# Tokens normalised in rows and turned on the chip, W2 chunks placed one by one

## The chip, the cores and the metric

The kernel runs on the 8 cores of one Trainium2 chip. Each core takes the same instructions with its own input, and the cores do not talk to each other. The metric is the device time in microseconds of the slowest core. Each core has TensorE (matrix products into PSUM), VectorE, ScalarE, GpSimd and SyncE, which here issues the transfers. The profile calls them PE, DVE, ACT, POOL and SP.

## What is computed

One layer over 4 sequences of 2048 tokens with 512 channels. The normalised tokens feed an attention of the RWKV kind and a gated feed-forward network, and both are added to the input. Cut to what matters:

```
xn = layernorm(x)                                  # over the 512 channels, no weights
shifted = xn one token later
xr, xk, xv = mu_q * xn + (1 - mu_q) * shifted      # three mixes
r, k, v = xr @ Wr.T, xk @ Wk.T, xv @ Wv.T
att = (sigmoid(r) * wkv_scan(k, v, w, u)) @ Wo.T   # scan along the tokens, one state a channel
hidden = fwht(silu(xn @ W1.T) * (xn @ W3.T))       # 2048 hidden, Walsh-Hadamard transform
out = x + att + hidden @ W2.T
```

## The kernel before, in words

Each core owns 1024 tokens of one sequence and needs the 1024 tokens before them for the state of the scan, so it works on 4 groups of 512 tokens (`PREV_GROUPS` = 2 previous ones, then its own two). All products are made in float32r with the operands split into a high and a low part: high by high, high by low, low by high, three matmuls of 512 columns (`three`, L630 to L634). ScalarE makes the high parts; a subtraction on another engine makes the low parts.

The kernel has three stages. The **first stage** makes k and v of all groups and r of the own groups: ten rounds of four *units* (`UNITS` = 40). A unit is one 128-channel slice of a mix against one slice of a weight, 12 matmuls into four PSUM banks. For each unit ScalarE scales the shifted tokens into bank 0 or 1 (`mix_first`), VectorE adds the scaled tokens (`mix_whole`), ScalarE copies the high part into one of four `mix` buffers (`mix_high`), and VectorE subtracts for the low part (`mix_low`). So the mixes run at most `AHEAD` = 4 units ahead of TensorE. When a round ends, ScalarE copies its four banks away (`evacuate`). The six banks left over from the mixes go round among their users by `ROTATION`.

The Walsh-Hadamard transform is moved onto W2 in the same stage. W2 comes in 8 chunks of 128 x 1024. For each chunk ScalarE makes the high part (`chunk_hi`), GpSimd the low part of chunks 0 to 2 (`first_chunk_lo`, L560) and VectorE that of chunks 3 to 7 (`chunk_lo`, L1010). TensorE multiplies it with the 128 x 128 Hadamard matrix in four matmuls (`chunk_round`), ScalarE copies half of the result (`copy_odd`), VectorE adds and subtracts (`fold`, L1020), and GpSimd does three more stages of two instructions (`butterflies`, L572 and L573). SyncE stores the chunk. There are two buffers for the chunks (`CHUNK_BUF`); the place of buffer 1 is later that of `one`, into which ScalarE copies the first bank of the second stage (`copy`, L863). That copy waits until all eight chunks are stored. The list `ROUNDS` says where the chunks stand between the rounds: chunk 0 is before unit 0, the others before units 4, 12, 16, 20, 24, 28 and 32.

The tokens are loaded twice. Their rows (`load_rows`) serve the statistics (`token_stats`, L995). The transposed tokens (`x_t`, `load_columns`, 1 MB a group) are what is normalised. `spread_tokens` (L643) multiplies mean and inverse root by an identity, so that they stand along the columns of two banks in every partition, and `normalise` (L1031, L1035) subtracts and multiplies, eight VectorE instructions of 128 x 512 a group. The inverse root is one GpSimd instruction (`inverse_root`, L530).

The order of each engine is written out by hand. In the head, SyncE issues the first rows, `had`, the columns of group 0, the small loads `vec` and `on`, W2 chunk 0 and the four slices of Wk, then rows 1, chunk 1 and columns 1. GpSimd does `inverse_root(0)`, chunk 0, the four Wk slices, chunk 1, two Wv slices and then `inverse_root(1)`.

The **second stage**, the up projection, makes seven pieces for each pair of 128 hidden rows from sums of weights that GpSimd makes (`pair_sums`) and whose low parts it makes too (`weight_lo`, L535). For pair 0 GpSimd's order is: sums, the low part of unit 0 (for pieces 1 and 2), the butterflies of chunk 7, the low parts of units 3, 1 and 2. Piece 6, the third, needs unit 1 and the two banks that L863 frees. The **third stage** is the down projection. These two stages are not touched by the change.

## Time and profile before

| | us |
|---|---|
| three runs | 484.23, 466.44, 483.26 |
| the profiled execution | 466.76 |
| its span on the slowest core (core 1) | 465.0 |
| TensorE busy | 406.1 (87%) |
| VectorE busy | 376.9 (81%) |
| GpSimd busy | 297.6 (64%) |
| ScalarE busy | 251.6 (54%) |
| mean granted TensorE clock, cores 0 to 7 | 0.952 to 0.985 |

The spans of the eight cores are 461.1 to 465.0 us. The span is the time from the first to the last instruction. A matmul shows a length longer than its turn, since it overlaps with the next one; its turn is read from the starts. Idle time of an engine matters only where the chain to the end runs through it.

### The profile page before, as it was taken

The page shows a single profiled execution, that of the slowest core. Times are in us where ns is not written, and L with a number is a line of the kernel's source. Part 1 is how long each engine was busy: PE and PEld are TensorE (multiplying, and loading weights), DVE is VectorE, ACT ScalarE, POOL GpSimd, SP SyncE. Part 2 cuts the span into 40 slices and gives each one's busy share as a digit, 9 for nine tenths or more (in the row PEclk, how much of TensorE's full clock was granted, in tenths as well). Part 3 has the DMA queues.
Part 4 walks back from the last instruction along what each step waited for, and adds up shares of the span by engine and source line. Part 5 has one row for each costly group of instructions (what it writes and reads, how often), then busy time and mean ns, then how long its engine had stood idle before and what let it go on. Part 6 is the DMA issues. An engine that isn't in the chain of part 4 may idle for free.

```text
span 465.0 us, 5335 instructions; the slowest of 8 cores (461.1 to 465.0 us)
## 1 busy us (share of the span) xinstructions
PE 406.1 (87%) x1728; PEld 328.5 (71%) x1728; DVE 376.9 (81%) x456; ACT 251.6 (54%) x412; POOL 297.6 (64%) x231
## 2 busy tenths in 40 slices
PE   2152989997979999599998999999999999898997
PEld 2032868875758878487887888788778887676785
DVE  3382595869898999577999986989799899999924
ACT  1252546755467585488458558647843926172210
POOL 1144477782618989997996999999733372566210
PEclk9995899999779999799999999999999999999999
DMA  7965149137121120623325053141869923331004
GB/s 183 285 204 197 47 98 264 45 91 178 45 49 58 36 45 0 137 54 128 90 90 180 3 182 121 62 166 37 273 182 252 300 81 135 135 113 47 1 1 180
DMA packets 40859, 55.54 MB, mean 119 GB/s; under 512 B 19072, under 2 KB 19200, under 8 KB 40832
## 3 DMA queue, kind: packets, MB, share of 16 engines
q1 hardware_dynamic: 40832, 55.20, 40.6%
q8 instruction: 14, 0.23, 0.2%
q14 instruction: 13, 0.11, 0.1%
HBM read 40.51 MB, written 14.68 MB: 119 GB/s over the span
## 4 chain that ended last, share of the span: by engine, by line
PE 32%; POOL 23%; DVE 22%; ACT 10%; issue 8%; DMA 4%; SPq 1%; ACTq 0%; POOLq 0%; DVEq 0%
PE banks L632 10%; PE banks L633 10%; PE banks L634 10%; POOL w_unit L535 7%; POOL w_sums L548 3%; DMA w_a<-w_chunks 3%; POOL w_sums L549 3%; POOL w_sums L551 3%; POOL w_sums L553 2%; DVE z L1151 2%; DVE banks L1041 2%; DVE mix L1047 2%; DVE hs L1205 2%; DVE stats L995 2%; ACT e L844 1%
## 5 line engine op out<-in xcount | busy, mean ns | idle before, releaser
L632 PE MATMUL banks<-mix,w_kvr 128*128 128x512 f32 x160 | 66.8, 417 | 9.2 <-ACT kvr L773 4.4
L535 POOL TENSOR_TENSOR w_down<-raw,w_down 128x512 fp32r<-128x512 f32 x20 | 32.8, 1640 | 61.0 <-ACT w_down L806 61.0
L632 PE MATMUL banks<-w_down,hs 128*128 128x512 f32 x160 | 63.4, 396 | 4.6 <-issue 4.0
L633 PE MATMUL banks<-mix,w_kvr 128*128 128x512 f32 x160 | 65.5, 409 | 0.0
L634 PE MATMUL banks<-mix,w_kvr 128*128 128x512 f32 x160 | 65.2, 407 | 0.0
L634 PE MATMUL banks<-w_down,hs 128*128 128x512 f32 x160 | 62.7, 392 | 0.0
L633 PE MATMUL banks<-w_down,hs 128*128 128x512 f32 x160 | 62.4, 390 | 0.0
L764 ACT ACTIVATE mix<-banks 128x512 fp32r<-128x512 f32 x40 | 24.1, 602 | 53.2 <-PE banks L634 37.6
L535 POOL TENSOR_TENSOR w_unit<-w_sums,w_unit 128x512 fp32r<-128x512 f32 x32 | 45.5, 1448 | 9.5 <-ACT w_unit L806 9.5
L1047 DVE TENSOR_TENSOR mix<-banks,mix 128x512 fp32r<-128x512 f32 x40 | 27.4, 684 | 26.8 <-ACT mix L764 26.8
L632 PEld LDWEIGHTS banks<-mix,w_kvr 128*128 128x128 f32 x160 | 32.0, 200 | 18.7 <-issue 4.3
L632 PE MATMUL banks<-x_sums,w_unit 128*128 128x512 f32 x96 | 38.6, 402 | 5.7 <-ACT one L863 5.6
L632 PEld LDWEIGHTS banks<-w_down,hs 128*128 128x128 f32 x160 | 30.1, 188 | 13.4 <-issue 7.4
L634 PE MATMUL banks<-x_sums,w_unit 128*128 128x512 f32 x96 | 38.1, 397 | 0.0
L633 PE MATMUL banks<-x_sums,w_unit 128*128 128x512 f32 x96 | 38.1, 397 | 0.0
L632 PE MATMUL banks<-x_straight,w_unit 128*128 128x512 f32 x96 | 37.3, 389 | 0.0
L633 PE MATMUL banks<-x_straight,w_unit 128*128 128x512 f32 x96 | 37.3, 389 | 0.0
L634 PE MATMUL banks<-x_straight,w_unit 128*128 128x512 f32 x96 | 37.3, 389 | 0.0
L634 PEld LDWEIGHTS banks<-mix,w_kvr 128*128 128x128 f32 x160 | 32.0, 200 | 7.2
L633 PEld LDWEIGHTS banks<-mix,w_kvr 128*128 128x128 f32 x160 | 32.2, 201 | 6.6
L634 PEld LDWEIGHTS banks<-w_down,hs 128*128 128x128 f32 x160 | 30.0, 188 | 6.8
L633 PEld LDWEIGHTS banks<-w_down,hs 128*128 128x128 f32 x160 | 30.1, 188 | 6.4
(125 smaller groups left out, 1048.7 us busy)
## 6 DMA issues: line engine op xcount, KB each, us to landing
raw<-units_w SPq DMA_DIRECT2D x32, 256.0 KB, 3.4
hid<-hidden_late SPq DMA_DIRECT2D x16, 512.0 KB, 5.0
w_a<-w_chunks SPq DMA_DIRECT2D x8, 512.0 KB, 3.8
w_turned<-w_c SPq DMA_DIRECT2D x8, 512.0 KB, 4.0
hidden_late<-one SPq DMA_DIRECT2D x16, 256.0 KB, 4.2
hidden_late<-hid_b SPq DMA_DIRECT2D x16, 256.0 KB, 3.8
raw<-w_turned SPq DMA_DIRECT2D x16, 256.0 KB, 3.7
raw<-units SPq DMA_DIRECT2D x12, 256.0 KB, 4.5
```

What stands on the lines that cost most here:

```text
L535: pool.tensor_tensor(to[:, 1, :], split_source(name), to[:, 0, :].bitcast(f32), ALU.subtract)\
L548: pool.tensor_tensor(to[:, 1, :], w3[:, near], w3[:, far], ALU.add).then_inc(sums_made, 1)
L549: pool.tensor_tensor(to[:, 2, :], w1[:, near], w3[:, near], ALU.subtract).then_inc(sums_made, 1)
L551: pool.tensor_tensor(to[:, 0, :], to[:, 1, :], w1[:, near], ALU.subtract).then_inc(sums_made, 1)
L553: pool.tensor_tensor(to[:, 3, :], w1[:, far], to[:, 0, :], ALU.subtract).then_inc(sums_made, 1)
L632: pe.matmul(to, a_hi, b_hi, start=first, stop=False, skip_group_check=True)
L633: pe.matmul(to, a_hi, b_lo, start=False, stop=False, skip_group_check=True)
L634: return pe.matmul(to, a_lo, b_hi, start=False, stop=last, skip_group_check=True)
L764: act.activation(mix[:, n % AHEAD, 0, :], bank[n % MIX_F], ACT.Copy).then_inc(mix_hi, 1)
L995: dve.bn_stats(stats[:, g, t, :], rows[:, g % 2, t, :]).then_inc(stats_made, 1)
L1041: dve.scalar_tensor_tensor(f, own_columns(g, kt), vec[:, q, kt:kt + 1], f, ALU.mult, ALU.add).then_inc(mix_full, 1)
L1047: dve.tensor_tensor(m[:, 1, :], bank[n % MIX_F], m[:, 0, :].bitcast(f32), ALU.subtract)\
```

## The change

The transposed input is gone. `normalise` works on the rows in place, one VectorE `tensor_scalar` for each 128 tokens (minus the mean, times the inverse root, both read per partition). `turn_tokens` multiplies each 128 x 128 block of the rows by an identity, which puts the turned block into a bank, 16 matmuls a group, and `copy_turned` moves the four banks to where the columns stood: on VectorE for groups 0 and 1, on ScalarE for groups 2 and 3. The six banks go round in pairs; a round takes two pairs, and the third one is free for turned tokens and chunks. `TURN_AT` and `W2_AT` give the unit before which each half group is turned and each chunk multiplied. All low parts of chunks are made on GpSimd, between stages 2 and 3 of the butterflies of the chunk before. The small loads, the identity and the Hadamard matrix are issued by ScalarE. Statistics of group 0 come in two halves. The chunk buffers are swapped, so that the copy into `one` waits for seven stores. The work on the state (`PREV_AT`, `EXP_AT`, `SUMS_AT`) and the inputs of the up projection are placed earlier.

```diff
-CHUNK_BUF = [c % 2 for c in range(W2_CHUNKS)]
+CHUNK_BUF = [(c + 1) % 2 for c in range(W2_CHUNKS)]
-ROUNDS = [("w2", 0), (0, K), ("w2", 1), (0, V), (1, K), ("w2", 2), (1, V), ("w2", 3), (2, K), ("w2", 4),
-          (2, V), ("w2", 5), (2, R), ("w2", 6), (3, K), ("w2", 7), (3, V), (3, R)]
+ROUNDS = [(0, K), (0, V), (1, K), (1, V), (2, K), (2, V), (2, R), (3, K), (3, V), (3, R)]
-ROTATION = (4, 5, 2, 3, 6, 7)
-TOK_AT = {1: 1, 2: 8, 3: 17}
+ROTATION = ((4, 5), (2, 3), (6, 7))
+TURN_AT = {(0, 0): 0, (0, 1): 0, (1, 0): 3, (1, 1): 5, (2, 0): 11, (2, 1): 13, (3, 0): 19, (3, 1): 23}
+W2_AT = (6, 9, 14, 17, 21, 25, 29, 33)
+VECTOR_COPIES = (0, 1)
...
-PREV_AT = (19, 21, 22, 23)
+CHUNK_HI_AT = (None, 6, 10, 14, 17, 21, 25, 29)
+PREV_AT = (12, 18, 19, 21)
+EXP_AT = (13, 20, 22, 24)
+SUMS_AT = (22, 23, 25, 26)
@@ sync
             for t in range(TT):
                 load_first_rows(t)
...
+            load_raw(0)
+            load_raw(1)
+            load_rows(1)
+            load_raw(2)
+            load_raw(3)
             load_w2(0)
+            load_raw(RAW_AT[V, 0])
+            load_raw(RAW_AT[V, 1])
             load_w2(1)
@@ gpsimd
-            inverse_root(0)
-            first_chunk_lo(0)
...
+            inverse_root(0, slice(0, 2))
+            inverse_root(0, slice(2, TT))
+            weight_lo((K, 0))
+            weight_lo((K, 1))
+            inverse_root(1)
+            weight_lo((K, 2))
+            weight_lo((K, 3))
+            chunk_lo(0)
             for kt in range(KT):
                 weight_lo((V, kt))
...
+            for c in range(W2_CHUNKS):
+                butterfly(c, 1)
+                butterfly(c, 2)
+                if c + 1 < W2_CHUNKS:
+                    chunk_lo(c + 1)
+                if c in (0, 2):
+                    inverse_root(2 + c // 2)
+                butterfly(c, 3)
+                if c == 2:
+                    for kt in range(KT):
+                        weight_lo((R, kt))
+                if c == W2_CHUNKS - 2:
+                    pair_sums(0)
+                    for i in range(2):
+                        weight_lo(("u", 0, i))
@@ tensor
+            def turn_tokens(g, half_):
+
+                for kt in (2 * half_, 2 * half_ + 1):
+                    b = BANKS["turn", (g, half_)][kt % 2]
+                    wait_bank(pe, b, ("turn", (g, half_)))
                     for t in range(TT):
...
+                        pe.wait_ge(rows_ready, TT * g + t + 1)
+                        last = pe.matmul(banks[:, b, t * P:(t + 1) * P], rows[:, g % 2, t, kt * P:(kt + 1) * P],
+                                         eye[:, :], start=True, stop=True)
+                    last.then_inc(turned, 1)
@@ scalar
-                        wait_w2_stored(act, W2_CHUNKS)
+                        wait_w2_stored(act, W2_CHUNKS - 1)
...
+            act.dma_start(eye[:, :], identity).then_inc(eye_loaded, 16)
+            act.dma_start(vec[:, :, :], vectors).then_inc(vec_loaded, 16)
+            act.dma_start(on[:, :], goes_on).then_inc(vec_loaded, 16)
+            act.dma_start(had[:, :], hadamard).then_inc(had_loaded, 16)
@@ vector
+            def normalise(g, t):
+                if g or t in (0, 2):
+                    dve.wait_ge(rstd_made, g + 2 if g else 1 + t // 2)
+                a = rows[:, g % 2, t, :]
+                dve.tensor_scalar(a, a, mean_var[:, g, t, 0:1], rstd[:, g, t:t + 1], ALU.subtract, ALU.mult)\
+                    .then_inc(rows_ready, 1)
+
+            def copy_turned(g, half_):
+                for kt in (2 * half_, 2 * half_ + 1):
+                    dve.wait_ge(turned, KT * g + kt + 1)
+                    dve.tensor_copy(own_columns(g, kt), bank[BANKS["turn", (g, half_)][kt % 2]])\
+                        .then_inc(xn_ready[g], 1)
...
+            copy_turned(0, 0)
             dve.wait_ge(vec_made, 3)
-            normalise(0, 0)
-            normalise(0, 1)
             mix_whole(0)
             mix_whole(1)
+            copy_turned(0, 1)
             mix_low(0)
-            normalise(0, 2)
             mix_low(1)
             mix_whole(2)
-            fold(0)
-            normalise(0, 3)
+            mix_whole(3)
+            token_stats(1, range(2))
             mix_low(2)
-            mix_whole(3)
-            token_stats(1, range(TT))
+            mix_low(3)
+            token_stats(1, range(2, TT))
             token_mean_var(1)
-            mix_low(3)
             mix_whole(4)
+            for t in range(TT):
+                normalise(1, t)
```

## Rows read from the trace of the kernel before

**Rows 1.** View of stretches; the line of columns stands first; the last stretch overlaps.

```profile
core 1: us, PE busy (x) PEld busy (x) DVE busy (x) ACT busy (x) POOL busy (x), PEclk, DMA share, GB/s
24.00:46.57 22.57, 9.65 (x33) 7.12 (x33) 13.42 (x26) 8.84 (x15) 10.68 (x8) 0.76 0.63 195
46.57:112.42 65.85, 62.84 (x284) 51.12 (x283) 49.66 (x85) 38.52 (x68) 43.44 (x33) 0.98 0.47 114
112.42:132.24 19.82, 13.52 (x47) 10.59 (x47) 18.06 (x23) 9.19 (x16) 9.44 (x6) 0.81 0.30 88
132.24:181.60 49.36, 48.40 (x200) 39.45 (x201) 46.97 (x56) 35.61 (x63) 37.17 (x26) 0.94 0.16 38
181.60:192.10 10.50, 5.79 (x27) 4.50 (x25) 6.58 (x3) 3.55 (x6) 10.42 (x8) 0.87 0.46 62
192.10:465.00 272.90, 262.14 (x1128) 212.21 (x1128) 234.88 (x246) 150.59 (x239) 182.77 (x146) 0.99 0.39 123
0.00:181.60 181.60, 138.16 (x576) 111.76 (x577) 135.42 (x208) 97.46 (x169) 104.43 (x79) 0.92 0.44 117
```

**Rows 2.** Timeline of TensorE: start, length; idle before it and who ended it.

```profile
24.03 0.77 PE L679 MATMUL banks<-w_parts,had_r 128*128 128x512 f32 x1 [11.04 <-POOL w_parts L560]
...
35.37 1.65 PE L643 MATMUL banks<-had,mean_rstd 128*128 128x128 f32 x8 [4.03 <-DVE mean_rstd L1002]
...
44.84 2.08 PE L643 MATMUL banks<-had,mean_rstd 128*128 128x128 f32 x8 [7.83 <-POOL mean_rstd L530]
...
115.31 0.80 PE L632 MATMUL banks<-mix,w_kvr 128*128 128x512 f32 x1 [2.88 <-DVE xt_own L1035]
...
132.24 0.77 PE L632 MATMUL banks<-mix,w_kvr 128*128 128x512 f32 x1 [3.42 <-ACT kvr L773]
...
192.09 0.77 PE L632 MATMUL banks<-x_sums,w_unit 128*128 128x512 f32 x1 [4.71 <-ACT one L863]
```

**Rows 3.** Timeline of TensorE: one spread, and the first matmul after two W2 chunks.

```profile
70.45 2.02 PE L643 MATMUL banks<-had,mean_rstd 128*128 128x128 f32 x16 [1.00 <-ACT kv_prev L773]
...
146.98 0.39 PE L632 MATMUL banks<-mix,w_kvr 128*128 128x512 f32 x1
...
158.78 0.39 PE L632 MATMUL banks<-mix,w_kvr 128*128 128x512 f32 x1
```

**Rows 4.** Timeline of all engines in the head, and two loads of the DMA view.

```profile
7.91 0.69 DVE L995 BATCH_NORM_STATS2 stats<-rows 128x6 f32<-128x512 f32 x1 [0.33 <-DMA rows<-x_rows]
...
18.01 0.21 ACT L889 ACTIVATE exp_w<-vec 128x4 f32<-128x4 f32 x1 [15.98 <-DMA on<-goes_on]
...
43.78 1.01 POOL L530 TENSOR_TENSOR mean_rstd<-var_eps,half 128x4 f32<-128x4 f32 x1
...
on<-goes_on SPq DMA_DIRECT2D x1, 0.5 KB, 13.6
```

**Rows 5.** Groups by form, GpSimd up to 192 us: weight, chunk, butterfly.

```profile
L535 POOL TENSOR_TENSOR w_kvr<-raw,w_kvr 128x512 fp32r<-128x512 f32 x12 | 15.2, 1295 | 8.7 <-ACT w_kvr L806 8.7
...
L560 POOL TENSOR_TENSOR w_parts<-w_a,w_parts 128x1024 fp32r<-128x1024 f32 x3 | 7.1, 2366 | 23.0 <-ACT w_parts L813 23.0
...
L572 POOL TENSOR_TENSOR w_a<-w_b 128x512 f32<-128x512 f32 x8 | 10.3, 1290 | 29.4 <-DVE w_b L1021 29.4
```

**Rows 6.** Timeline where POOL and DVE meet, and where the up projection starts.

```profile
126.59 2.31 DVE L1056 SCALAR_TENSOR_TENSOR kv_prev<-ramp,decay,kv_prev 128x1024 f32<-128x1024 f32 x1
...
127.78 2.25 POOL L573 TENSOR_TENSOR w_c<-w_b 128x512 f32<-128x512 f32 x1
...
189.40 4.97 POOL L535 TENSOR_TENSOR w_unit<-w_sums,w_unit 128x512 fp32r<-128x512 f32 x4
...
191.34 1.09 ACT L863 ACTIVATE one<-banks 128x512 f32<-128x512 f32 x2 [6.87 <-DMA w_turned<-w_c]
```

**Rows 7.** Groups by form, VectorE up to 192 us: normalising, chunk low part.

```profile
L1031 DVE TENSOR_TENSOR xt_own<-xt_own,banks 128x512 f32<-128x512 f32 x8 | 5.4, 681 | 0.0
...
L1010 DVE TENSOR_TENSOR w_parts<-w_a,w_parts 128x1024 fp32r<-128x1024 f32 x5 | 8.6, 1723 | 0.0
```

More of the change, by code:

```diff
@@ L246, in build @@
         rows_loaded = [None] + [sem(f"rows_loaded{g}") for g in range(1, GROUPS)]
-        xt_loaded = [sem(f"xt_loaded{g}") for g in range(GROUPS)]
         raw_loaded = [sem(f"raw_loaded{i}") for i in range(RAW)]
@@ L315, in wait_bank @@
                 if b in BANKS[before]:
[L316 to L317 removed]
+                    if before[0] == "turn":
+                        g, half_ = before[1]
+                        eng.wait_ge(xn_ready[g], 2 * (half_ + 1))
                     elif before[0] == "w2":
@@ L526, in _, with inverse_root @@
         def _(pool):
-            def inverse_root(g):
-                pool.wait_ge(var_made, g + 1)
+            def inverse_root(g, tiles=slice(0, TT)):
+                pool.wait_ge(var_made, g + 2 if g else 1 + (tiles.start > 0))
                 pool.wait_ge(const_made, 2)
-                pool.tensor_tensor(mean_rstd[:, g, 1, :], var_eps[:, g, :], half[:, :], ALU.pow).then_inc(rstd_made, 1)
+                pool.tensor_tensor(rstd[:, g, tiles], var_eps[:, g, tiles], half[:, tiles], ALU.pow)\
+                    .then_inc(rstd_made, 1)
             def weight_lo(name):
@@ L573, in butterfly @@
                 pool.tensor_tensor(second, a, b, ALU.subtract).then_inc(butterflied, 1)
-            def butterflies(c):
-                for stage in range(1, 4):
-                    butterfly(c, stage)
             def hidden_low(i, h):
@@ L634, in three @@
                 return pe.matmul(to, a_lo, b_hi, start=False, stop=last, skip_group_check=True)
-            def spread_tokens(g):
-                for a in range(2):
-                    pe.wait_ge(rstd_made if a else mean_copied, g + 1)
-                    if g:
-                        wait_bank(pe, BANKS["tok", g][a], ("tok", g))
-                    for t in range(TT):
-                        last = pe.matmul(banks[:, BANKS["tok", g][a], t * P:(t + 1) * P],
-                                         mean_rstd[:, g, a, t:t + 1].to_broadcast([P, P]), had[:, 1, :],
-                                         start=True, stop=True)
-                    last.then_inc(spread, 1)
@@ new lines, in mix_unit @@
+            def mix_unit(n):
+                i, _, q, kt = unit(n)
+                of = BANKS[ROUNDS[i]]
+                pe.wait_ge(split_lo, KT * q + kt + 1)
+                pe.wait_ge(mix_lo, n + 1)
+                w, a = w_kvr[:, KT * q + kt, :, :], mix[:, n % AHEAD, :, :]
+                for m in range(KT):
+                    if kt == 0:
+                        wait_bank(pe, of[m], ROUNDS[i])
+                    col = slice(m * P, (m + 1) * P)
+                    last = three(bank[of[m]], w[:, 0, col], w[:, 1, col], a[:, 0, :], a[:, 1, :],
+                                 kt == 0, kt == KT - 1)
+                    if kt == KT - 1:
+                        last.then_inc(bank_done, 1)
+                if kt < KT - 1:
+                    last.then_inc(unit_used, 1)
@@ L1248, in _ @@
-                if n == 5:
-                    dve.wait_ge(xn_ready, KT * PREV_GROUPS)
+                for (g, half_), at in TURN_AT.items():
+                    if n + 1 == at and g in VECTOR_COPIES:
+                        copy_turned(g, half_)
+                for g, at in ((2, 6), (3, 14)):
+                    if n in (at, at + 1):
+                        token_stats(g, (2 * (n - at), 2 * (n - at) + 1))
+                    if n == at + 1:
+                        token_mean_var(g)
+                    if n == at + 3:
+                        for t in range(TT):
+                            normalise(g, t)
```

321 lines of the change are left out of this document (120 added, 201 removed).

## The prediction

> **What bounds the kernel now.** I read the view of stretches first, then TensorE's timeline for what ends each idle time, then the groups and timelines of the engines that end them. The span splits at three points. From 192.1 us on, TensorE is busy 262.1 of 272.9 us [rows 1]; no line of that part is changed, so I carry the 272.9 us over. The first stage ends near 181.6 us, with pieces 1 and 2 behind it and then a wait of 4.71 us [rows 1, 2]. In the first 46.57 us TensorE does one unit and chunk 0; its waits there are ended by GpSimd and VectorE, 11.04, 4.03 and 7.83 us [rows 2].
>
> A matmul's turn at full clock: 52 of them lie between 146.98 and 158.78 us, 0.227 us each, so a unit is 2.72 us and a chunk 0.91 us [rows 3]. A spread (8 fp32 matmuls, 16 records) is 2.02 us at full clock, 0.253 us each; half a spread at 44.84 us took 2.08 us, 0.52 us each, which is the half clock [rows 2, 3]. The stretch from 46.57 to 181.6 us is 135.0 us: 39 units 106.1, 7 chunks 6.4, two spreads 4.0; 18.5 remain, which are waits (2.88 and 3.42 us, the rest near 1 us each) and the half clock after the long ones: its mean is 0.81 in the stretch from 112.4 to 132.2 us [rows 1, 2].
>
> **Head.** Before, vec and on stand behind 1 MB of columns in SyncE's queue: on took 13.6 us and released its readers at 18.01 us [rows 4]. Then Wk and chunk 0 go one after another through GpSimd (1.30 us a slice, 2.37 us a chunk [rows 5]), and inverse_root(1) stands behind chunk 1 and two Wv slices, until 43.78 us [rows 4]. The change takes 4 MB of columns and both chunks out of this chain. Step by step: the last rows of group 0 are there at 7.91 us and their statistics at 8.6 [rows 4]; aggregate, inverse root (1.01 us [rows 4]) and normalising end at 11.4. The 16 turning matmuls, partly started at 9.9, take 0.52 us each until the clock rises, so they end at 17 to 18.7. Copies, mix_first, mix_whole, mix_high and mix_low are 0.7 us each (681 ns for 512 elements [rows 7]); mix_low(0) is done and unit 0 starts at 18.6. Units 0 and 1 are then free to run, but GpSimd does Wk slice 2 only after inverse_root(1), and that waits for VectorE: mix_low(0) and (1), mix_whole(2), a round trip to ScalarE, mix_whole(3), two statistics, two mix_low, two statistics, in all about 8.5 us from 18.6, so 27. Inverse root and one slice (1.01 + 1.30): **unit 2 at 29.2 us**. Bounds: 26, if the turning runs at full clock (16 x 0.27 us less, of which 3 count); 36, if on takes its 13.6 us again and TensorE runs at half clock throughout. TensorE waits some 4 us before unit 2, so I charge the half clock again: 4.7 us at half clock before [rows 2], 2.3 us lost.
>
> The Trainium skill (DMA: Bandwidth & Descriptors, Queues, rings and completion order) says that SyncE and ScalarE each own a queue row and that a DMA engine goes round among rows with work. By that the small loads no longer stand behind the rows; the 13.6 us show the queueing, and nothing before shows the second row.
>
> **Middle.** From unit 2: 38 units 103.4, 8 chunks 7.3, turning of groups 1 to 3 is 48 x 0.253 = 12.1 us (the spreads that go are 2.0 us a group), together 122.8 us.
> VectorE loses 32 normalising instructions (32 x 0.68 = 21.8 us) and 5 low parts (8.6 us [rows 7]), and gets 16 row instructions and 8 copies. The trace has no large tensor_scalar; I take 0.68 us, the nearest row of that length; were it nothing, VectorE would have 10.9 us less, and the path the 2.7 us of group 0 at most. 135.4 - 30.4 + 16.3 - 0.7 = 120.6 us in 167: it is no longer full as it was from 112.4 to 132.2 (18.06 of 19.82 us [rows 1]), so the waits of 2.88 and 3.42 us and their half clock go. ScalarE gets 8 copies, 97.5 + 4.8 = 102 us, hidden beside TensorE.
>
> The Trainium skill (VectorE: DVE Perf Modes, The perf-mode tier table) gives an fp32 tensor_scalar in SBUF twice the rate of a tensor_tensor; an estimate by it is 0.4 us, which would take another 4 us off VectorE and nothing off the path.
>
> GpSimd gets the low parts of five more chunks, 5 x 2.37 = 11.8 us, to 116 us by the end of the stage, and they now stand in a chain with TensorE. From the start of chunk c: unit done, four matmuls 0.91, half copied 0.6, fold 1.4, with handovers 3.3 us; two butterfly stages 4 x 1.29 = 5.2 and the next low part 2.4 make **10.9 us until chunk c+1 can be multiplied**. TensorE has, between chunks, 0.9 + 3 x 2.72 = 9.1 us (0 to 1, 2 to 3), 11.8 us (4 to 5 has a turning more, 5 to 6, 6 to 7), and 13.8 us (3 to 4, with a turning; but there GpSimd has an inverse root, 1.0, and four Wr slices, 5.2, on top of a backlog). That gives waits of 1.8 (chunk 1), 2.0 (3), 3.7 (4, with the state's instructions), 0.7 (6) and about 1 us for rows of group 2, whose normalising stands only one unit ahead of their turning: **9 us**. GpSimd's 1.29 us become 2.25 us while VectorE works on two inputs in SBUF [rows 6]; that is in the 3.7. One of these waits is as long as the 2.88 us that brought the half clock; I charge 3 us for it.
>
> **Start of the up projection.** Piece 6 needs unit 1 from GpSimd, which stands behind chunk 7's butterflies; before, its four low parts started at 189.40 and the first ended near 190.7, while the copy L863 waited for the last store until 191.34 us [rows 6]. The swapped buffers take away only the difference, 1.4 us. Behind chunk 6 GpSimd now also has chunk 7's low part (2.4), but meets fewer two-input instructions of VectorE, since the sums of the state are earlier. I get 0 to 4 us of wait, and take 2.
>
> **Sum.** 29.2 + 2.3 + 122.8 + 9 + 3 + pieces 1 and 2 (24 matmuls) 5.5 + 2 = 173.8 us for piece 6, against 192.1. With 272.9: a span of 446.7. The profiled execution took 466.76 with a span of 465.0, so 1.8 us lie around it: **448.5 us**, 3.9% under it. One of the three runs before agrees with the profiled execution (466.44); the two near 484 were longer, and I forecast an execution like the profiled one.
>
> **Rivals.** (a) The chunk chain decides (slower). Place: TensorE waiting for a low part from GpSimd. If VectorE's new row instructions and the state's slow every butterfly to 2.25 us, the chain is 3.3 + 4 x 2.25 + 2.4 = 14.7 us a chunk, so waits of 5.6 or 2.9 us, each with 3 us of half clock: for seven chunks 48 us in place of my 12, so 485 us. It decides against the change once the waits with their clock loss exceed 30 us, 4.3 us a chunk. Against it: most of VectorE's work reads a bank as one input, and beside it GpSimd's mean is 1.29 us [rows 5]. 7%. The Trainium skill (GPSIMD Engine Reference, Specifications) has the shared interface contend both with two SBUF inputs and with a two-port mode, into which the row instructions would fall; the trace agrees on the first [rows 6].
> (b) The gain is half given back (within 2%). Waits of (a) at some chunks, or unit 2 at 36, or the 12.1 us of turning with copies that arrive late for a round: 10 to 15 us more, 458 to 464 us. 14%.
> (c) More gain: the chunk waits overlap with each other, since a wait lets GpSimd catch up, and none brings the half clock; unit 2 at 26: 3 + 6 + 3 less, 436 us. 14%.
> (d) The columns were hidden anyway, and the head's gain is lost in waits for W2 or Wv loads: the head must move at least 1 MB of rows, 1 MB of Wk and 1 MB of rows before unit 3. Against it: 3 MB at the 195 GB/s of the stretch from 24 us on [rows 1] are 16 us, before units 2 and 3. If it holds, only the waits of the middle go, and what turning adds stays: 465 to 470 us. 3%.
>
> **How the numbers follow.** Forecast case 62%, 441 to 457 us. Faster by over 2% means under 457.4 us; about 2% is what a measurement of this kernel can tell from no change. Faster: the forecast 62, (c) 14 and 3 of (b), 0.79. Within 2%: 11 of (b) and 2 of (d), 0.13. Slower: (a) 7 and 1 of (d), 0.08. The range of 8 in 10, into (c) and (b): 437 to 465 us.
>
> **What would show it.** After: a matmul of unit 2 near 29 us; no L1031 columns and no wait of 2.9 or 3.4 us ended by VectorE's normalising; TensorE waiting for GpSimd at chunks 1, 3 and 4, in sum under 10 us; piece 6's first matmul near 174 us, ended by a w_unit low part and not by the store; 273 us behind it. It is wrong if unit 2 starts after 36 us, if GpSimd's waits exceed 30 us, or if the part behind piece 6 changes its length.

## The result and the profile after

| | before | after |
|---|---|---|
| median, us | 475.21 | 487.91 |
| four runs, us | 484.23, 466.44, 483.26, 467.16 | 486.26, 489.56, 482.64, 505.8 |
| span of the profiled execution, us | 465.0 | 484.4 |
| TensorE busy | 406.1 | 437.5 |
| VectorE busy | 376.9 | 378.5 |
| GpSimd busy | 297.6 | 306.6 |
| ScalarE busy | 251.6 | 257.1 |
| mean granted clock of the cores | 0.952 to 0.985 | 0.904 to 0.916 |

The ratio is 1.038, with an interval of 1.021 to 1.055: the change made the kernel slower. Both kernels have executions in which some cores run at a lower mean clock and end later (in one of the kernel before, 480.36 us on another chip, cores 4 to 7 at 0.901 to 0.916 took 475.7 to 478.6 us and the others 461.4 to 465.9), and the ratios leave out those that this made clearly longer, so they aren't quotients of the medians. The page of the profiled execution after (the span, the busy slices of two engines, the granted clock, the chain that ended last):

```profile
span 484.4 us, 5459 instructions; the slowest of 8 cores (476.7 to 484.4 us)
PE   0768978975996999999999999999999999898997
DVE  3786655757989666685899957979989899999934
PEclk9977989977888688888888889999999999999999
PE 63%; DVE 22%; ACT 4%; issue 4%; POOL 4%; DMA 2%; SPq 0%; ACTq 0%; DVEq 0%; POOLq 0%
```

Two things differ from before. The first is the granted clock. It stands at 8 tenths from the eleventh slice to the twenty-fourth, but for one slice, and all eight cores have it; read closely, on core 6, it was 0.81 from 124.2 to 157.4 us and from 164.3 to 287.2 us. A unit took 3.15 us there instead of 2.72. This has no counterpart in the profile before, and I had forecast nothing of it. The second is the order of events. The stretches of core 6 (start and end, length, busy time of each engine with its number of instructions, clock, DMA share, GB/s):

```profile
24.00:54.37 30.37, 24.19 (x103) 19.50 (x101) 21.41 (x32) 13.97 (x25) 11.54 (x8) 0.83 0.41 104
54.37:126.17 71.80, 59.21 (x246) 47.42 (x245) 48.74 (x72) 38.51 (x66) 47.33 (x34) 0.88 0.34 79
126.17:198.94 72.77, 67.78 (x257) 55.97 (x256) 55.07 (x62) 43.59 (x75) 54.49 (x37) 0.78 0.18 45
205.25:484.40 279.15, 270.43 (x1129) 220.31 (x1127) 235.10 (x246) 148.43 (x236) 182.44 (x146) 0.94 0.38 119
```

The splits are the starts of unit 6, unit 21, piece 1 and piece 6. Where each stands, in us from the span's start (the first column is the profiled core before; the third and fourth are two cores of the same changed kernel in another execution, whose granted clock had no long stretch at 0.81; more of it below):

| start of | before, core 1 | after, core 6 | repeat, core 0 | repeat, core 3 |
|---|---|---|---|---|
| unit 0 | 25.87 | 22.35 | 21.47 | 21.13 |
| unit 2 | 50.79 | 32.22 | 31.34 | 31.01 |
| unit 3 | 53.53 | 39.44 | 38.27 | 38.10 |
| unit 9 | 75.05 | 67.21 | 66.17 | 65.97 |
| unit 14 | 89.61 | 89.00 | 87.95 | 87.76 |
| unit 18 | 104.54 | 106.76 | 102.94 | 102.75 |
| unit 19 | 107.26 | 119.03 | 117.97 | 113.04 |
| unit 21 | 118.03 | 126.17 | 126.23 | 120.45 |
| unit 29 | 149.69 | 162.58 | 161.05 | 155.25 |
| piece 1 | 181.78 | 198.94 | 193.09 | 187.25 |
| piece 6 | 192.09 | 205.25 | 202.86 | 197.04 |
| third stage | 345.30 | 364.60 | 355.37 | 349.38 |
| end | 464.98 | 484.37 | 475.27 | 469.00 |

The reader should follow the lead over before. On core 6 it is 18.6 us at unit 2 and 14.1 at unit 3; at unit 14 it is 0.6 us, and at unit 19 it has become a lag of 12 us, all ahead of the first clock of 0.81 at 124.2 us. TensorE's waits in the timeline of core 6 show where it went (start, length, instruction, then in brackets the idle time before it and what ended it):

```profile
22.35 0.47 PE L616 MATMUL banks<-mix,w_kvr 128*128 128x512 f32 x1 [1.47 <-DVE mix L1031]
32.22 0.80 PE L616 MATMUL banks<-mix,w_kvr 128*128 128x512 f32 x1 [4.15 <-POOL w_kvr L521]
44.48 0.47 PE L616 MATMUL banks<-mix,w_kvr 128*128 128x512 f32 x1 [2.03 <-DVE xt_prev L1006]
65.33 0.80 PE L656 MATMUL banks<-w_parts,had_r 128*128 128x512 f32 x1 [2.65 <-POOL w_parts L546]
...
100.18 0.79 PE L656 MATMUL banks<-w_parts,had_r 128*128 128x512 f32 x1 [2.86 <-POOL w_parts L546]
111.67 0.46 PE L627 MATMUL banks<-eye,rows 128*128 128x128 f32 x2 [2.01 <-DVE rows L1000]
...
116.88 2.50 PE L627 MATMUL banks<-eye,rows 128*128 128x128 f32 x10 [1.69 <-DVE rows L1000]
158.15 0.80 PE L616 MATMUL banks<-mix,w_kvr 128*128 128x512 f32 x1 [4.99 <-ACT kvr L756]
```

None of the waits of before is left [rows 2], and the columns are gone. In their place stand others: a weight slice of GpSimd before unit 2, a copy of turned tokens on VectorE before unit 4, low parts of W2 chunks before units 9 and 17, rows before unit 19, and an evacuation before unit 29. The waits for rows come from VectorE and the one at unit 29 only seems to come from ScalarE. The timelines of VectorE, GpSimd and ScalarE, same core, same columns:

```profile
108.92 7.91 DVE L1000 TENSOR_SCALAR rows<-rows,mean_var,rstd 128x512 f32<-128x512 f32 x4
...
153.11 2.18 DVE L1056 TENSOR_SCALAR state<-found,on 128x12 f32<-128x12 f32 x1
155.33 1.18 DVE L1058 TENSOR_SCALAR state<-state,start 128x4 f32<-128x4 f32 x1
```

```profile
111.32 1.33 POOL L558 TENSOR_TENSOR w_b<-w_a 128x512 f32<-128x512 f32 x1
112.61 1.44 POOL L559 TENSOR_TENSOR w_b<-w_a 128x512 f32<-128x512 f32 x1
114.01 2.52 POOL L546 TENSOR_TENSOR w_parts<-w_a,w_parts 128x1024 fp32r<-128x1024 f32 x1
```

```profile
156.55 1.06 ACT L816 ACTIVATE x_straight<-xt_own 128x1024 fp32r<-128x1024 f32 x1 [6.84 <-DVE state L1058]
157.52 2.04 ACT L756 ACTIVATE kvr<-banks 128x512 f32<-128x512 f32 x4
```

Four row instructions (the `tensor_scalar` that normalises 128 tokens) took 7.91 us, where I had 4 x 0.68 = 2.7. And even VectorE instructions on 12 and 4 elements took 2.18 and 1.18 us beside GpSimd; in the kernel before they took 1.14 and 1.21. The last fence is the wait at unit 29: `input_hi(0)` (L816) is issued before unit 26, stands behind the state of the scan on VectorE (L1058), and holds up the evacuation (L756) that is queued behind it on ScalarE. In the page's groups (busy us, mean ns of one, then idle time and its releaser):

```profile
L1031 DVE TENSOR_TENSOR mix<-banks,mix 128x512 fp32r<-128x512 f32 x40 | 27.3, 686 | 30.9 <-ACT mix L747 30.7
L627 PE MATMUL banks<-eye,rows 128*128 128x128 f32 x128 | 23.6, 344 | 20.1 <-DVE rows L1000 20.0
L1000 DVE TENSOR_SCALAR rows<-rows,mean_var,rstd 128x512 f32<-128x512 f32 x16 | 22.6, 1469 | 0.5 <-POOL rstd L515 0.5
L546 POOL TENSOR_TENSOR w_parts<-w_a,w_parts 128x1024 fp32r<-128x1024 f32 x8 | 20.3, 2533 | 4.4 <-ACT w_parts L796 4.4
L558 POOL TENSOR_TENSOR w_a<-w_b 128x512 f32<-128x512 f32 x8 | 10.3, 1288 | 42.3 <-DVE w_b L1018 42.3
```

The row instruction has a mean of 1469 ns, more than twice the mix of the same length. Of the 20.0 us that TensorE waited for rows, 13.0 are in the head, before the first unit. On GpSimd the butterfly of the last row keeps its length of before [rows 5], and the low part of a chunk has 2533 ns against 2366. All 48 butterfly instructions of 128 x 512 took 69.8 us, and 74.3 in the groups of before. So for the row instructions VectorE pays, and GpSimd hardly. It is not so beside longer VectorE instructions: eight of the 48 butterflies took 2.14 to 2.28 us, and each of these lies beside one of VectorE on operands in SBUF that took 1.2 us or more, as in [rows 6].

### The profile page after: what moved, and what is told of

It is laid out like the page before. It is cut to its first block, busy times and chain, and to the rows that moved or that the text cites. A ratio compares the mean times of both kernels' runs of the same rounds, so it can differ in the third digit from the quotient of the medians.

```text
span 484.4 us, 5459 instructions; the slowest of 8 cores (476.7 to 484.4 us)
## 1 busy us (share of the span) xinstructions
PE 437.5 (90%) x1792; PEld 356.9 (74%) x1792; DVE 378.5 (78%) x440; ACT 257.1 (53%) x420; POOL 306.6 (63%) x237
## 4 chain that ended last, share of the span: by engine, by line
PE 63%; DVE 22%; ACT 4%; issue 4%; POOL 4%; DMA 2%; SPq 0%; ACTq 0%; DVEq 0%; POOLq 0%
PE banks L616 20%; PE banks L618 19%; PE banks L617 19%; DVE rows L1000 5%; PE banks L627 3%; DVE z L1135 2%; DVE banks L1025 2%; DMA rows<-x_rows 2%; DVE hs L1189 2%; DVE mix L1031 1%; DVE res L1298 1%; PE banks L656 1%; POOL w_parts L546 1%; DVE z L1129 1%; DVE kv_prev L1050 1%
## 5 line engine op out<-in xcount | busy, mean ns | idle before, releaser
L616 PE MATMUL banks<-mix,w_kvr 128*128 128x512 f32 x160 | 70.5, 441 | 12.6 <-ACT kvr L756 5.0
L617 PE MATMUL banks<-mix,w_kvr 128*128 128x512 f32 x160 | 69.0, 431 | 0.0
L618 PE MATMUL banks<-mix,w_kvr 128*128 128x512 f32 x160 | 68.9, 431 | 0.0
L521 POOL TENSOR_TENSOR w_unit<-w_sums,w_unit 128x512 fp32r<-128x512 f32 x32 | 47.3, 1504 | 14.0 <-ACT w_unit L789 14.0
L616 PEld LDWEIGHTS banks<-mix,w_kvr 128*128 128x128 f32 x160 | 34.7, 217 | 21.4 <-POOL w_kvr L521 7.0
L627 PE MATMUL banks<-eye,rows 128*128 128x128 f32 x128 | 23.6, 344 | 20.1 <-DVE rows L1000 20.0
L618 PEld LDWEIGHTS banks<-mix,w_kvr 128*128 128x128 f32 x160 | 34.4, 215 | 7.7
L617 PEld LDWEIGHTS banks<-mix,w_kvr 128*128 128x128 f32 x160 | 34.7, 217 | 7.2
L616 PEld LDWEIGHTS banks<-w_down,hs 128*128 128x128 f32 x160 | 30.0, 188 | 13.4 <-issue 7.3
L618 PE MATMUL banks<-x_straight,w_unit 128*128 128x512 f32 x96 | 39.5, 411 | 0.0
L616 PE MATMUL banks<-x_straight,w_unit 128*128 128x512 f32 x96 | 39.4, 411 | 0.0
L617 PE MATMUL banks<-x_straight,w_unit 128*128 128x512 f32 x96 | 39.4, 411 | 0.0
L617 PE MATMUL banks<-x_sums,w_unit 128*128 128x512 f32 x96 | 39.4, 411 | 0.0
L616 PE MATMUL banks<-x_sums,w_unit 128*128 128x512 f32 x96 | 39.4, 411 | 0.0
L618 PE MATMUL banks<-x_sums,w_unit 128*128 128x512 f32 x96 | 39.4, 411 | 0.0
L627 PEld LDWEIGHTS banks<-eye,rows 128*128 128x128 f32 x128 | 21.1, 247 | 23.2 <-issue 14.4
```

What stands on the lines that cost most here:

```text
L521: pool.tensor_tensor(to[:, 1, :], split_source(name), to[:, 0, :].bitcast(f32), ALU.subtract)\
L616: pe.matmul(to, a_hi, b_hi, start=first, stop=False, skip_group_check=True)
L617: pe.matmul(to, a_hi, b_lo, start=False, stop=False, skip_group_check=True)
L618: return pe.matmul(to, a_lo, b_hi, start=False, stop=last, skip_group_check=True)
L627: last = pe.matmul(banks[:, b, t * P:(t + 1) * P], rows[:, g % 2, t, kt * P:(kt + 1) * P], eye[:, :], start=True, stop=True)
```

## The experiments

No kernel below leaves a part of the computation out. "Before" is the time of the kernel before on the same chip. Spans and starts are those of the slowest core of the profile unless a core is named.

### The change again, and two theories of the slow row instruction

The first experiment was to show how much is the 0.81 clock and how much the change, and why the row instruction is slow. `e_after` is the changed kernel as it is.

> The changed kernel once more, for a trace in which TensorE's clock is not at 0.81 from 124 to 287 us. If the clock alone made the kernel slower, cores at a mean clock above 0.955 end at 445 to 455 us, as I had forecast. If the gain of the head was spent by waits in the first stage, they end at 466 to 470 us, with unit 21 at the same 120 to 126 us.

Measured: 476.44 us against 469.33 before, ratio 1.020 (1.017 to 1.023), and on a third chip (`e_after2`, the same kernel) 475.39 against 467.86, ratio 1.017 (1.010 to 1.023).

> The changed kernel again, beside the three that follow. Its ratio to the kernel before should be 1.02 on a chip that grants the full clock, and higher where the clock falls to 0.81 in this kernel and not in the other.

The granted clock of `e_after` was 0.957 to 0.971 on the eight cores, and they ended at 467.8 to 475.3 us: the second of the two expectations held. So the change by itself costs close to 2% (7 to 9 us), and what the first comparison has beyond that is the clock at 0.81. In the 482.64 us of the first comparison it shows from core to core: cores 3 and 7, at a mean clock of 0.974 and 0.967, ended at 467.7 and 469.0 us, and the four at 0.911 to 0.919 at 475.1 to 480.8. In the profiled execution 0.81 cost about 0.43 us in each of the units 21 to 39 and 6.1 us between piece 6 and the third stage (159.35 us against 153.21 before). That the changed kernel provokes this clock is not shown: in the profiled executions of the two repeats it did not appear for long, and the kernel before has cores at the same mean clock, ending some 13 us later, in other executions (above).

`e_stt` does the same arithmetic with the two-input instruction, the inverse root as a second input repeated along the row:

```diff
-                dve.tensor_scalar(a, a, mean_var[:, g, t, 0:1], rstd[:, g, t:t + 1], ALU.subtract, ALU.mult)\
-                    .then_inc(rows_ready, 1)
+                dve.scalar_tensor_tensor(a, a, mean_var[:, g, t, 0:1], rstd[:, g, t:t + 1].to_broadcast([P, C]),
+                                         ALU.subtract, ALU.mult).then_inc(rows_ready, 1)
```

> Rows are normalised by VectorE with scalar_tensor_tensor, whose second tensor is the inverse root repeated along the row. If what makes the row instructions 1.47 us long is the mode in which tensor_scalar reads through both SBUF ports, they fall to about 0.7 us and unit 21 comes 8 us earlier. If it is any second SBUF read, repeated scalar included, while GpSimd runs, they stay above 1.2 us and unit 21 stays within 3 us.

`e_rows_act` takes the rows off VectorE: ScalarE normalises them with one activation each, scale = inverse root, bias = minus mean times inverse root, which GpSimd makes with one small instruction behind each inverse root.

```diff
+            def normalise(g, t):
+                ...
+                act.activation(a, a, ACT.Identity, bias=shift[:, g, t:t + 1], scale=rstd[:, g, t:t + 1])\
+                    .then_inc(rows_ready, 1)
...
-                dve.tensor_scalar(a, a, mean_var[:, g, t, 0:1], rstd[:, g, t:t + 1], ALU.subtract, ALU.mult)\
```

> Rows are normalised by ScalarE (16 activations of 0.7 us) instead of VectorE's tensor_scalar, everything else as in the changed kernel. Theory 1, VectorE's row instructions wait for GpSimd: the 22.6 us of them leave VectorE, the wait before unit 19 (7.5 us above its turn) and the one before unit 11 (2.5) fall to under 1 us each, and the start of unit 21 comes 8 to 12 us earlier. Theory 2, the chain of chunks through GpSimd sets the pace: unit 21 moves by less than 3 us, since the wait goes over to the chunks at 9, 17 and 21.

Measured: `e_stt` 484.08 us, ratio 1.035 (1.031 to 1.039); `e_rows_act` 466.06 us, ratio 0.997 (0.994 to 0.999). The row instructions in the three kernels (the view by source line: shortest, median and longest ns, first and last start), first `e_after`, then `e_stt`, then `e_rows_act`:

```profile
L1000 DVE TENSOR_SCALAR rows<-rows,mean_var,rstd x16: 535/1484/5376, 10.4 to 113.2; 128x512 f32<-128x512 f32 x16
```

```profile
L1000 DVE SCALAR_TENSOR_TENSOR rows<-rows,mean_var,rstd x16: 739/1750/4098, 10.8 to 118.9; 128x512 f32<-128x512 f32 x16
```

```profile
L748 ACT ACTIVATE rows<-rows,shift,rstd x16: 797/801/814, 8.4 to 104.4; 128x512 f32<-128x512 f32 x16
```

The same instruction on the same bytes lasts 535 ns or ten times that. What decides is GpSimd, as the timelines of `e_after`, core 0, show (VectorE's line first, then GpSimd's):

```profile
105.10 6.78 DVE L1000 TENSOR_SCALAR rows<-rows,mean_var,rstd 128x512 f32<-128x512 f32 x2
...
107.71 1.26 POOL L558 TENSOR_TENSOR w_a<-w_b 128x512 f32<-128x512 f32 x1
108.93 1.26 POOL L559 TENSOR_TENSOR w_a<-w_b 128x512 f32<-128x512 f32 x1
110.27 1.32 POOL L558 TENSOR_TENSOR w_b<-w_a 128x512 f32<-128x512 f32 x1
111.56 1.44 POOL L559 TENSOR_TENSOR w_b<-w_a 128x512 f32<-128x512 f32 x1
112.96 2.52 POOL L546 TENSOR_TENSOR w_parts<-w_a,w_parts 128x1024 fp32r<-128x1024 f32 x1
```

The first of the two row instructions lasts from 105.10 to 110.47 (5.38 us) and ends 0.28 us after the GpSimd instruction that ends at 110.19 (108.93 + 1.26). The second ends at 111.88, again 0.28 us after the one that ends at 111.59. Of the 16 row instructions on this core, 13 lie beside a weight slice, a chunk or a butterfly of GpSimd, and each of the 13 ends 0.28 or 0.29 us after the end of one of GpSimd's. The other three take 0.54 us, two of them beside the inverse root, which works on a few elements only. The other seven cores show the same for every row instruction over 0.55 us. The one of 5.38 us sat through four such ends, of weight slices and a butterfly that followed each other without a gap, before its turn came. Beside them GpSimd's own instructions of 512 elements go from 1.26 us to 1.32 and 1.44, 1.50 at most. The Trainium skill (SBUF — State Buffer, Who interferes with whom) says that the two engines' shared ports are given to whoever issues first, for the whole of its instruction, while the other waits. The traces agree that the row instruction waits in full for GpSimd's to end, and the 5.38 us show that VectorE was passed over at several ends running.

`e_stt` refutes the idea that only `tensor_scalar` is hit, the form that takes 0.54 us alone: with a second input read from SBUF it is as bad, a mean of 1737 ns. The instruction that adds to a bank (L1025, one input in PSUM) has 0.75 us in the changed kernel as in the kernel before, beside the same GpSimd work. `e_rows_act` shows the price: 10.4 us of the median, though ScalarE needs 0.80 us for each row instruction. That is the price of having them on VectorE, their undisturbed 16 x 0.54 us included; the wait for GpSimd is not priced alone by this edit. Unit 21 starts at 112.8 us (core 5) instead of 120.5 to 126.2. Its waits of TensorE (line, and who ended them; total us, times, longest) still hold this; of the first line 9.4 us are the one wait for the first rows:

```profile
PE banks L634 <- ACT rows L748: 13.0, 6, 9.4
PE banks L663 <- POOL w_parts L553: 7.8, 4, 2.9
PE banks L623 <- ACT kvr L770: 5.9, 1, 5.9
PE banks L623 <- POOL w_kvr L528: 4.6, 1, 4.6
PE banks L623 <- POOL w_unit L528: 4.2, 1, 4.2
```

### The 5.9 us before unit 29

`e_late` leaves the rows on VectorE and moves the inputs of the up projection one unit back, behind the state:

```diff
-                if n in (26, 28, 30):
+                if n in (27, 29, 31):
...
-                if n in (27, 29, 31):
-                    input_lo(n // 2 - 13)
+                if n in (28, 30, 32):
+                    input_lo(n // 2 - 14)
```

> ScalarE makes the inputs of the up projection one unit later (27, 29, 31 in place of 26, 28, 30), VectorE's low parts of them too. Theory 1 on the wait of 5 us at 153 us: ScalarE stood 6.8 us on the state made by VectorE and so emptied the banks of the round late; then this wait goes and unit 29 comes 5 us earlier against unit 28, 8 with the half clock behind it. Rival: the banks are late because of VectorE's lag itself; then unit 28 to 29 keeps at least 4 us of wait.

Measured: 474.61 us, ratio 1.012 (1.007 to 1.017), against 1.020 of `e_after` on the same chip: 0.8%, or 3.6 us. (The medians, which take in every execution, lie 1.8 us apart.) From unit 28 to unit 29 it is 5.70 us where `e_after` had 11.88: the wait for the evacuation is gone, and the half clock there lasts 3.4 us instead of 6.8. Of these 6.2 us, 3.6 are left at the end by the ratios; the rest is given back to waits that the late evacuation had covered. In the timeline of TensorE, core 1, GpSimd's low parts are now late at two chunks:

```profile
150.86 0.50 PE L656 MATMUL banks<-w_parts,had_r 128*128 128x512 f32 x1 [1.78 <-POOL w_parts L546]
166.54 0.50 PE L656 MATMUL banks<-w_parts,had_r 128*128 128x512 f32 x1 [1.99 <-POOL w_parts L546]
195.31 0.50 PE L616 MATMUL banks<-x_sums,w_unit 128*128 128x512 f32 x1 [3.07 <-POOL w_unit L521]
```

`e_act_late` joins this edit with `e_rows_act`, on another chip, where the kernel before took 476.83 us.

> Both at once: rows normalised by ScalarE, and the inputs of the up projection one unit later. If the two causes are separate waits, their gains add: unit 28 to 29 takes 3.6 to 5.7 us in place of 11.9, and the span falls from 464.1 to 457 to 460 us. If they share a cause (VectorE's lag), the second brings under 2 us on top of the first.

Measured: 472.68 us, ratio 0.992 (0.990 to 0.994). From unit 28 to 29 it is 5.80 us (core 6). Against the 0.997 of `e_rows_act` alone that is 0.4% for the edit, some 2 us, under the 3.6 of `e_late`; but the two ratios come from different chips, and on this one the traces have many short stretches at 0.81.

### GpSimd's chain

Three kernels on top of `e_act_late` try the rest of the waits. `e_u1` makes the low parts of unit 1 of the up projection ahead of chunk 7's butterflies, since piece 6 waited for them.

```diff
-                    for i in range(2):
-                        weight_lo(("u", 0, i))
-            for u in (3, 1, 2):
+                    for u in (0, 1):
+                        for i in range(2):
+                            weight_lo(("u", u, i))
+            for u in (3, 2):
```

> As the one before, and GpSimd makes the low parts of unit 1 of the first pair ahead of the butterflies of the last chunk, not behind them (ScalarE's high parts to match). If piece 6 waits for these low parts, as the trace says (4.2 us, and the half clock behind it), the time from piece 1 to piece 6 falls from 9.8 to 5.5 us and the whole by 4 to 6 us. If another wait is right behind (the low parts of unit 2, needed two pieces later), under 2 us come of it.

Measured: 473.53 us, ratio 0.993 (0.990 to 0.995), no gain. From piece 1 to piece 6 it is 5.44 us (core 0), the pure work of 24 matmuls, so the wait is gone there. It stands two pieces on, where a bank is needed that the copy L863 reads only after the stores of the chunks (core 0, timeline of TensorE):

```profile
189.05 0.68 PE L624 MATMUL banks<-x_sums,w_unit 128*128 128x512 f32 x1 [4.78 <-ACT two L863]
```

`e_spread` adds to `e_u1` a later place for chunks 1 and 3 (before units 10 and 18 instead of 9 and 17) and halves the block of four Wr slices in GpSimd's order:

```diff
-W2_AT = (6, 9, 14, 17, 21, 25, 29, 33)
+W2_AT = (6, 10, 14, 18, 21, 25, 29, 33)
...
-                if c == 2:
-                    for kt in range(KT):
+                if c in (2, 3):
+                    for kt in range(2 * c - 4, 2 * c - 2):
```

> As the one before, with the chunks at 10 and 18 in place of 9 and 17, and the low parts of Wr split over two chunks. A chunk can be multiplied 10.9 us after the one before by my sum, and 3 units give it 9.1. If the chain of chunks through GpSimd is the price, the waits of 2.65 and 2.86 us and the half clock behind each go, 6 to 8 us in all. If the wait only goes over to the turning at 11 and 19 or to chunk 4 at 21, under 2 us.

Measured: 468.52 us, ratio 0.983 (0.979 to 0.986), 5.0 us under `e_u1`. There is no wait for the low parts of chunks 1 and 3: they were a matter of one unit's distance each. In their place TensorE waits 1.27 and 1.23 us ahead of the turnings of units 11 and 19 (core 0), where `e_u1` had 2.65 and 2.86 us. In the mean of the eight cores the lead over `e_u1` is 6.1 us at unit 19, 6.3 at piece 1 and 5.7 at the end (462.7 against 468.4), in line with the 5.0 us of the medians. Chunk 4 still waits 2.10 us where it waited 2.54, so what splitting the Wr slices gave by itself is not shown, and is small there.

`e_vlo` gives the low parts of chunks 3 to 7 back to VectorE, as before the change, on top of `e_act_late`:

```diff
+            def chunk_lo(c):
+                dve.wait_ge(w2_hi, c + 1)
+                dve.wait_ge(w2_stored[CHUNK_BUF[c]], 16 * (c // 2))
+                dve.tensor_tensor(*chunk_split(c), ALU.subtract).then_inc(late_lo, 1)
```

> As the first of these four (rows on ScalarE, inputs later), with the low parts of chunks 3 to 7 back on VectorE as in the kernel before. If having all of them on GpSimd costs time, the wait of 2.9 us before the chunk at 17 goes, and the one before piece 6 shrinks by 2 us: 455 us or less. If it only frees GpSimd where it was idle, the span stays within 2 us, or grows since VectorE gets back 8.6 us or more.

Measured: 470.78 us, ratio 0.988 (0.985 to 0.991), 1.9 us under `e_act_late`. So "all low parts on GpSimd" costs a little; it is not what made the change slow.

### GpSimd stands aside

If the row instructions are slow only because GpSimd runs, it must be enough to keep GpSimd still while they run. `e_aside` is the changed kernel with one wait more, behind each inverse root:

```diff
+                if g or tiles.start:
+                    pool.wait_ge(rows_ready, TT * (g + 1))
```

> The changed kernel; GpSimd waits after each inverse root until the rows of that group are normalised, so it does nothing beside VectorE's row instructions. If they are long because they wait for GpSimd's instruction to end, all 16 take 0.54 us (8.6 us in all, not 22 to 26), and the 10 to 15 us from unit 18 to unit 19 fall to 5 to 6. What GpSimd loses comes back at the chunks, so the span may not fall. If they are long for a reason of their own (reading two pointers, the rows' place), they stay at 1.3 us or more.

Measured: 474.53 us, ratio 1.014 (1.010 to 1.018). The row instructions by source line, and TensorE's longest wait (core 5, timeline):

```profile
L1002 DVE TENSOR_SCALAR rows<-rows,mean_var,rstd x16: 541/543/546, 11.4 to 103.8; 128x512 f32<-128x512 f32 x16
```

```profile
121.26 0.79 PE L658 MATMUL banks<-w_parts,had_r 128*128 128x512 f32 x1 [8.61 <-POOL w_parts L548]
```

All 16 take 0.54 us: 8.7 us in sum, where the changed kernel spent 22.6. So the presence of GpSimd's work is the cause of their length. From unit 18 to 19 it is 5.3 us on every core instead of 8.1 to 15.0 (`e_after`, eight cores). But GpSimd now stands still for 8.4 us before 104.4, and chunk 4 waits for its low part. The contention is moved, not removed, since GpSimd is one link of the chain.

### What the head was worth by itself, and everything together

`e_root` is the kernel before with one line moved: `inverse_root(1)` stands ahead of chunk 1 on GpSimd instead of behind chunk 1 and two Wv slices.

```diff
+            inverse_root(1)
...
-                if kt == 1:
-                    inverse_root(1)
```

> The kernel before with one line moved: inverse_root(1) ahead of chunk 1 and the Wv slices on GpSimd. The 7.83 us wait in the head ends with it, so unit 1 starts near 38.5 us in place of 46.57. If the head sets the end, 6 to 8 us come off the span (458). If the first stage takes it back at the next waits, as in the changed kernel, unit 21 is earlier by under 3 us and the span stays.

Measured: 458.49 us against 467.86 before, ratio 0.980 (0.977 to 0.982). The inverse root and the spread of group 1 (core 3, timeline of GpSimd and TensorE):

```profile
35.98 3.78 PE L642 MATMUL banks<-had,mean_rstd 128*128 128x128 f32 x16 [2.76 <-DVE mean_rstd L1001]
36.21 1.01 POOL L530 TENSOR_TENSOR mean_rstd<-var_eps,half 128x4 f32<-128x4 f32 x1 [6.04 <-DVE var_eps L1003]
```

Before, that instruction started at 43.78 us [rows 4]. Unit 1 starts at 38.38 us on core 1 instead of 46.57; of these 8.2 us, 8.0 are there at piece 1 (173.80 against 181.78) and the end comes 8.4 us earlier (456.62). `e_best` takes the changed kernel with all that helped: rows on ScalarE, inputs one unit later, unit 1 of the up projection first, chunks 1 and 3 later, low parts 3 to 7 on VectorE.

> All that helped together: rows on ScalarE, inputs later, unit 1 ahead of chunk 7, chunks at 10 and 18, low parts of chunks 3 to 7 on VectorE. With the 0.9825 and 0.988 of the two it joins, 0.975 to 0.98 of the kernel before if their gains add in part; 0.98 or above if VectorE's low parts only take the place of GpSimd's waits.

Measured: 458.95 us, ratio 0.981 (0.980 to 0.983). The cause of slowness is gone, and both kernels of this case are beaten, but it is no better than the one moved line. Its longest single wait behind the first rows is the copy again:

```profile
190.32 0.77 PE L625 MATMUL banks<-x_sums,w_unit 128*128 128x512 f32 x1 [5.45 <-ACT two L864]
```

`e_root` and `e_best` were not joined: the changed head has no chunk ahead of its inverse root, so there is nothing of that line left to move.

## Why the prediction was wrong, point by point

The forecast was 448.5 us, 3.9% under the execution profiled before; the measurement is 3.8% above before, outside the range of 437 to 465 us. The sum had 173.8 us for the start of piece 6 and 272.9 behind it. I compare with core 3 of `e_after`, where the 0.81 clock doesn't blur the terms; there piece 6 starts at 197.0 us, and the core ends at 469.0. The slowest core, 0, ends 6.3 us later; 5.6 of these arise between units 18 and 21, where its row instruction of 5.38 us lies.

| term | forecast | measured | off by |
|---|---|---|---|
| start of unit 2 | 29.2 | 31.0 | +1.8 |
| pure work up to piece 6 (122.8 + 5.5) | 128.3 | 128.3 | 0 |
| waits of TensorE (9 + 2) | 11 | 24.2 | +13.2 |
| half clock (2.3 + 3) | 5.3 | 13.5 | +8.2 |
| behind piece 6 | 272.9 | 272.0 | -0.9 |

The waits are read from TensorE's timeline (those over 0.3 us); the half clock is what remains of the 166.0 us. The view of waits of that core, from 30 to 198 us (total, times, longest), splits the third row, when the w_kvr wait ahead of unit 2 is left out:

```profile
PE banks L656 <- POOL w_parts L546: 6.9, 4, 2.9
PE banks L616 <- ACT kvr L756: 5.9, 1, 5.9
PE banks L627 <- DVE rows L1000: 5.3, 7, 1.1
PE banks L616 <- POOL w_unit L521: 4.2, 1, 4.2
PE banks L616 <- POOL w_kvr L521: 4.2, 1, 4.2
PE banks L616 <- DVE xt_prev L1006: 2.2, 1, 2.2
```

**The step that failed** is the sentence "I take 0.68 us, the nearest row of that length" for the row instruction. Between nothing and 0.68 us I bounded it on the wrong side: alone it takes 0.54, but beside GpSimd 1.48 in the median and up to 5.4, and GpSimd was to be busy for most of the stage. With it falls "it is no longer full" of VectorE: 16 instructions took 20 to 26 us instead of 10.9, and they came in blocks of four right ahead of their turning. [rows 6] had shown that the two engines meet, but I read the 2.25 us on GpSimd as the whole price and looked for the loss there. Rival (a) was the slower case and had the right two engines but the wrong payer: it put 2.25 us on every butterfly, which took 1.45 in the mean (69.8 us by 48). The rule of the Trainium skill that I had named beside it (GPSIMD Engine Reference, Specifications) has the two engines contend. For the row instructions the traces decide who waits: VectorE. What this step cost at most is shown by `e_rows_act`: 10.4 us, more than the whole loss against before, and the largest share that one edit accounts for of the 27 to 28 us between the forecast and the repeats.

**A wait that was left out.** The state's instructions were moved earlier and the first input with them. I had named the state as work that slows GpSimd, but not what is queued behind `input_hi(0)` on ScalarE: the evacuation of four banks, and TensorE behind that. It is 5.9 us, with half clock after it. `e_late` shows that it can be taken out, and that only 3.6 us come back, as the chunk chain was the next thing late.

**The half clock was charged for two waits and came at six.** I had 2.3 us for the wait at unit 2 and 3 us for one long wait behind it. On core 3 of `e_after` the granted clock stood at half in stretches that begin at 29.7, 43.3, 63.8, 108.2, 149.1 and 196.9 us, so around the waits before units 2, 4, 9, 19 and 29 and piece 6 (4.16, 2.18, 2.65, several near 1, 5.94 and 4.18 us). Between unit 2 and piece 6 that is 26.1 us at half clock, and TensorE worked in 22.7 of them, which loses 11.3 us; the other 2.2 of the 13.5 us are not accounted for. The term was right in kind and too small by 8.2 us, since more waits came than I had priced. The wait of 2.86 us before unit 17 did not bring it at once, and `e_u1` had its waits before units 9 and 17 (about 3 us each) at full clock throughout on core 0, while on core 6 half clock came with the first of them, so a wait of this length is no sure sign of it.

**The chunk chain** was right in mechanism and place for chunks 1 and 3: 2.65 and 2.86 us against my 1.8 and 2.0. At chunk 4, where I had 3.7, nearly nothing was left, since the wait for rows before unit 19 had let GpSimd catch up, as rival (c) has it; in `e_u1`, which has no such wait, chunk 4 waits 2.54 us. In sum 6.9 us (with small ones at chunks 5 and 7) against 8.

**Piece 6** waited 4.2 us where I took 2 of 0 to 4: a low part of GpSimd and not the store ended it, as said. `e_u1` shows that the store is only just behind: take the one away and the other costs the same two pieces later. The swapped chunk buffers gained nothing that could be seen.

**What held.** Unit 2 started at 31.0 to 32.2 us in bounds of 26 to 36, and it was the weight slice that it waited for. The first use of the small loads came at 7.50 us instead of 18.01, as forecast for loads that no longer stand behind 1 MB of columns. Behind piece 6, 272.0 to 272.4 us against 272.9 at the clock of before. The column reload and the waits of 2.9 and 3.4 us for normalising are gone. The head's lead of 14 us at unit 3 was real; it was spent by unit 14, before the slow rows of group 3 came. Those of groups 1 and 2 had their part in it: in the mean of the eight cores unit 14 starts at 87.8 us in `e_after` and at 81.2 in `e_rows_act`. The rest lies in the waits and the half clock at units 4 and 9, in the turning, and in chunk 0, which the kernel before had behind it by then. `e_root` shows that a lead of the head carries to the end if nothing behind it is made tighter: 8.2 us at unit 1, 8.4 at the end.

**Outside the forecast altogether** was the 0.81 clock of the profiled execution, up to 14 us of its 19.4 us over the span before (7.7 in units 21 to 39 and 6.1 in the up projection). Of the measured 3.8%, the repeats leave 1.7 to 2.0% to the change.

## What to carry to other kernels

Before work is put on VectorE as an instruction like the two row instructions here, with all its operands in SBUF, look at what GpSimd does at that moment: if it is busy, price the instruction by what GpSimd has running then, not by its own length, or give it to ScalarE at a longer but constant time. A moved instruction is to be followed twice: what it waits for in its new place, and what stands behind it on its own engine. And try the smallest edit for the gain one wants first; one moved line gave 2.0% here, as much as the rebuilt stage once it was repaired.

## What was unexpected of the hardware

- A VectorE row instruction of 0.54 us took 5.38 us and was passed over at four ends of GpSimd instructions, while GpSimd's grew from 1.26 to 1.50 us at most. Why it got no turn in between, no run shows. In the three traces of the changed kernel, on all their cores, the 300 row instructions of over 0.55 us each ended 0.28 or 0.29 us after a GpSimd instruction did.
- Even `state` instructions on 12 and 4 elements took 2.18 and 1.18 us beside GpSimd (153.11 and 155.33 us), each ending with one of GpSimd's, and 1.14 and 1.21 us in the kernel before.
- The granted clock stayed at 0.81 for 33 and 123 us in the profiled execution of the changed kernel, on all cores, while TensorE was busy for 90% of the span (87% before); in two other executions of the same kernel, on other chips, it did not, and the kernel before has cores with the same mean clock in other executions. What brings it on, no run shows.
